# The first piece of the small operands issued by ScalarE, and image 1 issued behind image 0

## The chip, the cores and the metric

The kernel runs on the 8 cores of one Trainium2 chip. Each core works by itself on its share of the batch. The time of a run is the device time of the slowest core, in microseconds. A profile is one execution, recorded on all cores; its page shows the slowest of them.

## What is computed

The input is a batch of 16 images of 256 channels and 16 x 16 pixels. Two blocks follow each other, each with a residual connection:

```python
x = x + conv_ref(ln_c(x), ...)          # normalised over channels, then deformable attention
t = to_tokens(x)
t = t + ffn_ref(ln_t(t), ...)           # normalised per token, then a soft mixture of experts
x = from_tokens(t, x)
```

The first block normalises x over its channels, with a gain and an offset per channel, and cuts each image into 4 patches of 8 x 8. In each patch it forms queries with 8 grouped projections, and from them, with a 6 x 6 depthwise convolution of stride 4, a GELU and a tanh, the offsets at which keys and values are sampled bilinearly from the patch. A small network of two hidden layers turns the log-scaled distance of each query to each sampled position into a bias on the attention scores; softmax, values and an output projection follow. The second block computes logits of every token against 1024 slots, a softmax over tokens or experts for dispatch and one over all slots for combine, and a hidden layer of 1024 with GELU between w1 and w2.

## The kernel before

Each of the 8 cores takes two images (`IMAGES = 2`), called image 0 and image 1, of 256 tokens (2 tiles of 128). The host only lays the operands out. All small weights and constants of both blocks lie in one array in memory, `small`, of 128 rows and `WIDTH` columns, and are copied into one tile, `cols`, in four pieces. The columns are ordered by first use: `FOR_QUERIES` ends the first piece (the identity for transposes, gain and offset by channel, wq, the convolution's taps: 425 columns, 212.5 KB), `FOR_BIAS` the second (602.5 KB), `FOR_SAMPLES` the third (842.5 KB), the rest is the fourth (385 KB).

The program is one block with a hand-written list of instructions for each engine; order on an engine is the order of its list, and between engines semaphores are waited for. All loads are issued by SyncE (SP), one after the other and nearly all ahead of any wait: image 0 (line 304, semaphore `x_loaded`), the first piece of the small operands (305, `early`), image 1 (306, `x1_loaded`), the second piece (307, `for_bias`), the third (308, `for_samples`), the slot embeddings (309), the fourth piece (310, `late`), w1 (311). w2 follows when w1 has been split (314), and the stores wait for the results.

The start of the work runs as follows.

- VectorE, `norm()`: `statistics(0)` waits for `x_loaded`, then `variance(0)`, then `statistics(1)`, which waits for `x1_loaded`, then `normed(0)`, `variance(1)`, `normed(1)`. Each `normed(m)` waits for an inverse square root from GpSimd, `norm_rstd(m)` (line 326).
- GpSimd: memsets, `norm_rstd(0)`, `norm_rstd(1)`, then `bias_weights()` (line 363), which waits for `for_bias`, and further preparation of the bias network.
- TensorE: `keep_clock(10)`, ten matmuls on a blank tile whose result nobody reads, then a wait for `early`, then `normed_channels(0)` and `(1)` (transposes of the normalised tokens, line 1272), `queries(0)` and `(1)` (1281), `keep_clock(6)`, `offsets()` (1289).
- ScalarE: `load_table(ACT.Gelu, 0)`, which waits for a memset of `warm` by GpSimd and applies a GELU to one column of it so that the function's table is loaded (line 945); `normed(0)` and `(1)` (952), which wait for the transposes and for `early`; `queries` (940), `offset_gelu()` (962).
- VectorE again: `offset_conv(0)` and `(1)` (522, 528), the products and sums of the convolution. `offset_gelu` writes `off_act`, and from it come the positions and sampling weights.

`early` is waited for by TensorE ahead of `normed_channels(0)`, by ScalarE in `normed`, and by GpSimd in `bias_row()`. VectorE's `offset_conv` reads columns of the same piece after `q_ready`, which lies behind those waits.

Later, TensorE works through the bias network, the attention and both images' mixtures of experts in an order written out by hand, almost without a gap.

Of the kernel before, what the change touches and what calls it, by code (L numbers as in the profile page):

```python
# [70 lines left out]
def _columns(widths):  # L71
    at = 0
    for name, width in widths:
        COLS[name] = (at, at + width)
        at += width
    return at
# [13 lines left out]
FOR_QUERIES = _columns(_FOR_QUERIES)  # L90
# [58 lines left out]
def program(nc, x, small, w1, w2, slot_embeds, out):  # L149

    TERMS = ((0, 0), (1, 0), (0, 1))
    with ExitStack() as scope:
        def sem(name):
            return scope.enter_context(nc.semaphore(name))

        def sb(name, shape, dt=F32, within=scope):
            return within.enter_context(nc.sbuf_tensor(name, shape, dt))
# [5 lines left out]
        cols = sb("small_operands", [P, WIDTH])  # L163

        def col(name):
            first, end = COLS[name]
            return cols[:, first:end]
# [101 lines left out]
        g = type("Signals", (), {n: sem(n) for n in names.split()})  # L269
# [30 lines left out]
        with nc.Block() as block:  # L300

            @block.sync
            def _(sp):
                sp.dma_start(xs[:, 0:TILES], x[0].rearrange("t p d -> p t d")).then_inc(g.x_loaded, 16)
                sp.dma_start(cols[:, 0:FOR_QUERIES], small[:, 0:FOR_QUERIES]).then_inc(g.early, 16)
                sp.dma_start(xs[:, TILES:TT], x[1].rearrange("t p d -> p t d")).then_inc(g.x1_loaded, 16)
                sp.dma_start(cols[:, FOR_QUERIES:FOR_BIAS], small[:, FOR_QUERIES:FOR_BIAS]).then_inc(g.for_bias, 16)
                sp.dma_start(cols[:, FOR_BIAS:FOR_SAMPLES], small[:, FOR_BIAS:FOR_SAMPLES]).then_inc(g.for_samples, 16)
                sp.dma_start(se_n, slot_embeds.rearrange("(e p) d -> p e d", p=P)).then_inc(g.se_got, 16)
                sp.dma_start(cols[:, FOR_SAMPLES:WIDTH], small[:, FOR_SAMPLES:WIDTH]).then_inc(g.late, 16)  # L310
                sp.dma_start(w1_in, w1.rearrange("(h p) f -> p h f", p=P)).then_inc(g.w1_got, 16)

                sp.wait_ge(g.w1_split, HALVES)
                sp.dma_start(w2_in, w2.rearrange("(f p) d -> p f d", p=P)).then_inc(g.w2_got, 16)
                for n in range(TT):
                    sp.wait_ge(g.y_ready, n + 1)
                    sp.dma_start(out[n // TILES, n % TILES], xs[:, n]).then_inc(g.stored, 16)
                sp.wait_ge(g.stored, 16 * TT)
# [619 lines left out]
            def _(act):  # L938
# [3 lines left out]
                def load_table(function, i):  # L942

                    act.wait_ge(g.warm_ready, 1)
                    act.activation(warm[:, i + 1:i + 2], warm[:, 0:1], function)

                def normed(m):
                    act.wait_ge(g.xnT_ready, m + 1)
                    act.wait_ge(g.early, 16)
                    for h in range(HALVES):  # L950
                        part = slice(h * TOK, (h + 1) * TOK)
                        act.activation(xn_ch[:, m, part], ps_normed[m][:, part], ACT.Identity,
                                       bias=col("ln_b_ch")[:, h:h + 1], scale=col("ln_g_ch")[:, h:h + 1])\
                            .then_inc(g.xn_ch_ready, 1)
# [155 lines left out]
                def slot_embeds_high(n):  # L1110
# [3 lines left out]
                    copy(se_p[0][:, d, half * BANK:(half + 1) * BANK], ring_bank("seT", 0, n)[:],  # L1114
                         scale=col("gamma_slot")[:, d:d + 1]).then_inc(g.se_hi_done, 1)

                load_table(ACT.Gelu, 0)
                normed(0)
                normed(1)
# [619 lines left out]
```

## Time and profile before

| what | us |
|---|---|
| time, median of 3 runs | 211.77 |
| lowest and highest of them | 211.09, 212.22 |
| time of the profiled execution | 211.3 |
| its span on the slowest core (core 2) | 209.5 |
| spans of all cores | 206.9 to 209.5 |
| issue to landing: images, 256 KB each (median) | 4.9 |
| issue to landing: first piece, 212.5 KB | 4.5 |

The span runs from the first to the last instruction of a core; the time of the execution holds what lies around it too. The profile names engines PE (TensorE; PEld its weight loads), DVE (VectorE), ACT (ScalarE), POOL (GpSimd) and SP (SyncE), and lines by L and a number. The figures in square brackets behind a row are the engine's idle time ahead of it and what ended it. PEclk is the share of TensorE's full clock that was granted.

### The profile page before, as it was taken

The numbers are of one execution on the slowest core, as the hardware profiler recorded it, in microseconds if no ns is written. First come the engines' busy times: TensorE is split into PE (matmuls) and PEld (weight loads), VectorE is DVE, ScalarE is ACT, GpSimd is POOL, SyncE is SP. The second block draws the span as 40 slices with busy tenths as digits, with TensorE's granted clock in tenths as the row PEclk, the third lists the DMA queues.
The fourth block names the chain that finished last, engine by engine and source line by source line (L and its number), as shares of the span: only waits on it lengthen the run. The fifth ranks groups of instructions, "written<-read, shape, count | busy, mean of one in ns | idle before, by whom it ended". The sixth has DMA issues, their size and how long they took to land.

```text
span 209.5 us, 3124 instructions; the slowest of 8 cores (206.9 to 209.5 us)
## 1 busy us (share of the span) xinstructions
PE 194.2 (93%) x1165; PEld 162.9 (78%) x1165; DVE 118.0 (56%) x233; ACT 95.1 (45%) x189; POOL 80.6 (38%) x79
## 2 busy tenths in 40 slices
PE   7256999999999999989999999999999999999994
PEld 5133678677677886879889887889899888999994
DVE  2449862889989799657714627909661212222251
ACT  2041777655465379752332517597630331312240
POOL 2196229947246100442742404004170333444400
PEclk9958599999999999999999999999999999999999
DMA  5997000051000000000000000000001000000001
GB/s 120 274 270 218 20 0 3 0 150 55 0 0 0 0 3 0 0 2 3 2 0 3 2 0 0 3 0 0 0 3 50 0 3 0 0 0 3 0 0 50
DMA packets 4062, 6.48 MB, mean 31 GB/s; under 512 B 208, under 2 KB 3408, under 8 KB 4048
## 3 DMA queue, kind: packets, MB, share of 16 engines
q1 hardware_dynamic: 4048, 6.29, 10.8%
q8 instruction: 9, 0.15, 0.3%
q14 instruction: 5, 0.04, 0.1%
HBM read 5.76 MB, written 0.52 MB: 30 GB/s over the span
## 4 chain that ended last, share of the span: by engine, by line
PE 77%; DVE 9%; DMA 3%; ACT 3%; POOL 3%; issue 2%; SPq 0%; ACTq 0%; DVEq 0%; POOLq 0%
PE bank L1255 58%; PE bank L1371 4%; DMA xs<-x 3%; PE bank L1455 2%; PE bank L1446 2%; PE bank L1368 2%; PE bank L1266 2%; DVE h L522 1%; DVE xn_tok L489 1%; PE bank L1436 1%; DVE xn_f L698 1%; POOL disp_hi L347 1%; PE bank L1297 1%; PE bank L1354 1%; DVE bias L630 1%
## 5 line engine op out<-in xcount | busy, mean ns | idle before, releaser
L357 POOL TENSOR_TENSOR hidden_lo<-h_f,hidden_hi 128x512 fp32r<-128x512 f32 x32 | 41.5, 1298 | 80.8 <-DVE hidden_hi L777 80.8
L777 DVE CAST hidden_hi<-h_f 128x512 fp32r<-128x512 f32 x32 | 21.5, 674 | 48.4 <-ACT h_f L1086 48.2
L1086 ACT ACTIVATE h_f<-bank,col_rec 128x512 f32<-128x512 f32 x32 | 21.8, 689 | 53.0 <-PE bank L1255 51.4
L1255 PE MATMUL bank<-comb_hi,hidden_hi 128*128 128x256 f32 x128 | 36.9, 288 | 0.7 <-issue 0.7
L1255 PE MATMUL bank<-comb_lo,hidden_hi 128*128 128x256 f32 x128 | 36.2, 283 | 0.0
L1255 PE MATMUL bank<-comb_hi,hidden_lo 128*128 128x256 f32 x128 | 36.2, 283 | 0.0
L1255 PE MATMUL bank<-z_hi,disp_hi 128*128 128x512 f32 x64 | 25.8, 403 | 0.3 <-issue 0.3
L1255 PEld LDWEIGHTS bank<-comb_hi,hidden_hi 128*128 128x128 f32 x128 | 24.4, 191 | 1.1 <-POOL hidden_lo L357 0.9
L1255 PE MATMUL bank<-z_hi,disp_lo 128*128 128x512 f32 x64 | 25.2, 393 | 0.0
L1255 PE MATMUL bank<-z_lo,disp_hi 128*128 128x512 f32 x64 | 25.2, 393 | 0.0
L1255 PEld LDWEIGHTS bank<-comb_hi,hidden_lo 128*128 128x128 f32 x128 | 24.5, 191 | 0.2
L1255 PEld LDWEIGHTS bank<-comb_lo,hidden_hi 128*128 128x128 f32 x128 | 24.5, 191 | 0.0
L1371 PE MATMUL bank<-small_operands,h 128*128 128x128 f32 x128 | 18.5, 288 | 0.0
L1371 PEld LDWEIGHTS bank<-small_operands,h 128*128 128x128 f32 x128 | 15.5, 191 | 3.9 <-issue 3.9
L339 POOL TENSOR_TENSOR h<-h,small_operands 128x512 f32<-128x512 f32 x11 | 12.0, 1101 | 10.3 <-ACT h L1003 10.3
L1266 PE MATMUL bank<-blank 128*128 128x512 f32 x33 | 13.2, 552 | 1.5 <-POOL blank L427 1.5
L1255 PEld LDWEIGHTS bank<-z_hi,disp_hi 128*128 128x128 f32 x64 | 12.0, 188 | 3.1 <-issue 0.7
L1255 PEld LDWEIGHTS bank<-z_lo,disp_hi 128*128 128x128 f32 x64 | 12.0, 187 | 2.8
L1255 PEld LDWEIGHTS bank<-z_hi,disp_lo 128*128 128x128 f32 x64 | 12.1, 188 | 2.1
L630 DVE TENSOR_REDUCE bias<-h 128x8 f32<-128x512 f32 x16 | 10.3, 675 | 4.7 <-POOL h L339 4.7
L997 ACT ACTIVATE h<-bank,small_operands 128x512 f32<-128x512 f32 x16 | 11.0, 684 | 3.1 <-PE bank L1350 1.9
L1266 PEld LDWEIGHTS bank<-blank 128*128 128x128 f32 x33 | 8.6, 273 | 4.1 <-POOL blank L427 1.5
(175 smaller groups left out, 374.6 us busy)
## 6 DMA issues: line engine op xcount, KB each, us to landing
w_in<-w SPq DMA_DIRECT2D x2, 1024.0 KB, 11.8
logits<-slot_embeds SPq DMA_DIRECT2D x1, 1024.0 KB, 17.0
small_operands<-small SPq DMA_DIRECT2D x1, 842.5 KB, 11.1
small_operands<-small SPq DMA_DIRECT2D x1, 602.5 KB, 9.0
xs<-x SPq DMA_DIRECT2D x2, 256.0 KB, 4.9
out<-xs SPq DMA_DIRECT2D x4, 128.0 KB, 1.7
small_operands<-small SPq DMA_DIRECT2D x1, 385.0 KB, 17.5
small_operands<-small SPq DMA_DIRECT2D x1, 212.5 KB, 4.5
```

What stands on the lines that cost most here:

```text
L339: pool.tensor_tensor(buf, buf, col("cpb_w3").unsqueeze(1).broadcast_to([P, KEYS, P]), ALU.mult)\
L357: pool.tensor_tensor(lo, h_f[:, i % 2], hi.bitcast(F32), ALU.subtract).then_inc(g.h_lo_ready, 1)
L630: dve.tensor_reduce(bias[:, TILES * m + t, :, 2 * pair:2 * pair + 2], h2[:, n % H2_BUFS].rearrange("p (j i m) -> p j i m", j=KEYS, i=2), a ...
L777: dve.tensor_copy(h_p[s % 2][0][:, fh * BANK:(fh + 1) * BANK], h_f[:, i % 2]).then_inc(g.h_hi_ready, 1)
L997: act.activation(h1[:, n % 2], ps_pre[n % 2], ACT.Relu, bias=col("cpb_b1")).then_inc(g.h1_ready, 1)
L1086: act.activation(h_f[:, i % 2], ring_bank("up", p, i)[:], ACT.Gelu, scale=col_rec[:, p, i // 2:i // 2 + 1])\
L1255: last = pe.matmul(ps, stationary[u], moving[v], start=first and i == 0 and j == 0, stop=final and i == len(steps) - 1 and j == len(TERMS) ...
L1266: pe.matmul((ring[RING_BANKS - 1] if bank is None else bank)[:], blank[:, 0:P], blank[:], start=True, stop=True)
L1368: pe.matmul(ps.rearrange("p (j m) -> p j m", m=P), b2_sum[:], b2_rows[:].unsqueeze(1).broadcast_to([BLOCK, KEYS, P]), start=True, stop=False)
L1371: last = pe.matmul(ps[:, tile(j)], h1[:, n % 2, tile(j)], col("cpb_w2"), start=False, stop=j == KEYS - 1)
L1446: last = pe.transpose(ps[:, tile(e)], dispT[:, 4 * half + e, tile(t)], ident)
L1455: last = pe.transpose(ps[:, e * TOK + t * P:e * TOK + (t + 1) * P], logits[:, t, tile(2 * k + e)], ident)
```

## The change

The issue of the first piece of the small operands is taken out of SP's list, where it stood between the two images, and put at the head of ScalarE's list, ahead of its first table load. It signals the same semaphore, `early`, and moves the same bytes; no wait is added or removed. SP's list now has image 1 second, and all its later issues one place earlier. ScalarE issues no other transfer.

```diff
--- before.py
+++ after.py
@@ -302,7 +302,6 @@
             @block.sync
             def _(sp):
                 sp.dma_start(xs[:, 0:TILES], x[0].rearrange("t p d -> p t d")).then_inc(g.x_loaded, 16)
-                sp.dma_start(cols[:, 0:FOR_QUERIES], small[:, 0:FOR_QUERIES]).then_inc(g.early, 16)
                 sp.dma_start(xs[:, TILES:TT], x[1].rearrange("t p d -> p t d")).then_inc(g.x1_loaded, 16)
                 sp.dma_start(cols[:, FOR_QUERIES:FOR_BIAS], small[:, FOR_QUERIES:FOR_BIAS]).then_inc(g.for_bias, 16)
                 sp.dma_start(cols[:, FOR_BIAS:FOR_SAMPLES], small[:, FOR_BIAS:FOR_SAMPLES]).then_inc(g.for_samples, 16)
@@ -1114,6 +1113,7 @@
                     copy(se_p[0][:, d, half * BANK:(half + 1) * BANK], ring_bank("seT", 0, n)[:],
                          scale=col("gamma_slot")[:, d:d + 1]).then_inc(g.se_hi_done, 1)
 
+                act.dma_start(cols[:, 0:FOR_QUERIES], small[:, 0:FOR_QUERIES]).then_inc(g.early, 16)
                 load_table(ACT.Gelu, 0)
                 normed(0)
                 normed(1)
```

## Rows read from the trace of the kernel before

**Rows 1.** Spans and mean granted TensorE clock of the cores.

```profile
core 2: 209.5 us, clock 0.967
...
core 4: 206.9 us, clock 0.984
...
core 7: 209.4 us, clock 0.967
```

**Rows 2.** The page of core 2: the chain that ended last, by engine.

```profile
PE 77%; DVE 9%; DMA 3%; ACT 3%; POOL 3%; issue 2%; SPq 0%; ACTq 0%; DVEq 0%; POOLq 0%
```

**Rows 3.** Chain that ended last, core 2: start us, us, what.

```profile
1.72 6.50 DMA xs<-x
...
19.70 0.33 ACT off_act L962
```

**Rows 4.** Timeline of core 2: start us, us, engine, line, what.

```profile
0.72 1.28 ACT L945 ACT_TABLE_LOAD   x1 [0.72 <-PEq L1724]
...
0.73 0.43 SPq L304 DMA_DIRECT2D xs<-x  x1
...
1.21 0.45 SPq L305 DMA_DIRECT2D small_operands<-small  x1
...
1.72 0.43 SPq L306 DMA_DIRECT2D xs<-x  x1
...
2.18 0.47 SPq L307 DMA_DIRECT2D small_operands<-small  x1
...
3.99 0.75 DVE L476 BATCH_NORM_STATS2 stats<-xs 128x6 f32<-128x256 f32 x2 [3.99 <-DMA xs<-x]
...
5.52 0.17 DVE L483 TENSOR_SCALAR vv<-mv 128x2 f32<-128x2 f32 x1
...
8.24 0.75 DVE L476 BATCH_NORM_STATS2 stats<-xs 128x6 f32<-128x256 f32 x2 [2.55 <-DMA xs<-x]
...
9.42 0.46 PEld L1272 LDWEIGHTS bank<-small_operands,xn_tok 128*128 128x128 f32 x4 [4.00 <-issue]
...
10.16 1.02 ACT L952 ACTIVATE xn_ch<-bank,small_operands 128x256 f32<-128x256 f32 x2 [7.94 <-PE bank L1272]
...
11.25 2.13 DVE L489 TENSOR_SCALAR xn_tok<-xs,mv,rstd 128x256 f32<-128x256 f32 x2 [0.82 <-POOL rstd L326]
11.28 0.61 POOL L363 CAST cpb_w<-small_operands 128x512 fp32r<-128x512 f32 x1
...
15.64 2.03 DVE L522 TENSOR_TENSOR h<-q,small_operands 128x100 f32<-128x100 f32 x4 [2.26 <-ACT q L940]
```

**Rows 5.** Stretches of core 2: busy us, PEclk, DMA share, GB/s.

```profile
2.00:3.00 1.00, 1.00 (x4) 0.71 (x4) 0.00 (x0) 0.21 (x2) 0.00 (x0) 1.00 0.92 260
3.00:4.00 1.00, 1.00 (x4) 0.81 (x3) 0.01 (x1) 0.00 (x0) 0.00 (x0) 1.00 1.01 209
4.00:5.00 1.00, 1.00 (x4) 0.80 (x3) 0.96 (x4) 0.00 (x0) 0.00 (x0) 1.00 0.93 114
```

**Rows 6.** The page, DMA issues: KB each, us from issue to landing.

```profile
small_operands<-small SPq DMA_DIRECT2D x1, 602.5 KB, 9.0
...
small_operands<-small SPq DMA_DIRECT2D x1, 212.5 KB, 4.5
```

**Rows 7.** Timeline of core 7.

```profile
8.13 0.75 DVE L476 BATCH_NORM_STATS2 stats<-xs 128x6 f32<-128x256 f32 x2 [2.46 <-DMA xs<-x]
...
11.14 0.74 DVE L489 TENSOR_SCALAR xn_tok<-xs,mv,rstd 128x256 f32<-128x256 f32 x2 [0.81 <-POOL rstd L326]
...
14.24 2.95 DVE L522 TENSOR_TENSOR h<-q,small_operands 128x100 f32<-128x100 f32 x4 [2.36 <-ACT q L940]
...
19.43 0.32 ACT L962 ACTIVATE off_act<-conv_sum,small_operands 128x32 f32<-128x32 f32 x1 [4.12 <-DVE conv_sum L528]
```

**Rows 8.** Stretch 20 to 27 us: core 2, then core 4.

```profile
20.00:27.00 7.00, 6.73 (x16) 5.01 (x17) 5.84 (x13) 4.09 (x8) 2.15 (x2) 0.52 0.08 33
...
20.00:27.00 7.00, 5.84 (x27) 3.92 (x25) 6.66 (x13) 6.08 (x13) 3.24 (x2) 1.00 0.03 12
```

## The prediction

> **What bounds the kernel now.** I read the spans of the cores first, because the time is that of the slowest: cores 2 and 7, at 209.5 and 209.4 us, against 206.9 for core 4 [rows 1]. The page comes next: TensorE holds 77% of the chain that ended last [rows 2]. So whatever is cut from a stretch in which TensorE is already full has to be TensorE work, while a microsecond cut before it is full moves all that follows. The chain in order of time shows such a stretch at the start: it runs through SP's issues, then through 6.50 us of the transfer of image 1, from 1.72 to 8.21, and from there through VectorE, GpSimd and TensorE to `off_act` at 19.70 [rows 3]. Nothing in that chain hangs on the second issue's transfer, the 212.5 KB of small operands.
>
> The timeline says why image 1, and not image 0, sets the pace. Image 0 is there at 3.99, when its statistics begin, and `variance(0)` ends at 5.52 + 0.17 = 5.69. But VectorE's list has `statistics(1)` ahead of `normed(0)`; it sits until 8.24, and TensorE's first transposes (9.42) and ScalarE's first `normed` (10.16) follow from that [rows 4]. The start of the statistics of image 1 to the start of `off_act` is 19.70 - 8.24 = 11.46 us, and from there to the end is 209.5 - 19.70 = 189.8.
>
> **The change, part by part.**
>
> *SP loses one issue.* SP's issues start at 0.73, 1.21, 1.72 and 2.18; each takes 0.43 to 0.47 us and the next begins some 0.5 later [rows 4]. Image 1 is now issued at 1.21 instead of 1.72: 0.51 earlier. Everything behind it on SP (the bias operands, the sampling operands, slot embeddings, the rest, w1) is issued up to 0.5 earlier too. No consumer of those transfers is on the chain in this stretch, except in the way told below.
>
> *Does 0.51 earlier at the issue become 0.51 earlier at the landing?* This is the open price. Between 2 and 5 us the 16 DMA engines are 0.92 to 1.01 busy [rows 5], so what orders the landings is the work ahead in the engines and not the issue alone. Image 0 (256 KB), the small piece (212.5 KB) and image 1 (256 KB) land 3.26, 4.5 and 6.5 us after their issues, thus at 3.99, 5.7 and 8.2 [rows 3, 4, 6]. The small piece isn't removed. Issued by ScalarE at about 0.72 it competes with image 0 from the first packet on, and the engines have 724.5 KB to move for the two images and the piece, as before. Lower bound of the gain: 0, if the piece still goes ahead of image 1 in full and the engines are the limit. Upper bound: image 1 takes the piece's place in the order. The piece landed at 5.7; image 1 has 43.5 KB (44.5 thousand bytes) more, at 114 to 209 GB/s 0.2 to 0.4 us, so about 6.0, which is 2.2 us earlier. A loss can't be excluded either and is the third rival. I take one issue slot, 0.5 us, because the rate at 3 to 5 us is far under that of 2 to 3 (209 and 114 against 260 GB/s) while the engines count as busy: they wait for packets there, and work that is queued 0.5 earlier on a second queue has waits to fill.
>
> Beside that row stands a rule of the Trainium skill, "DMA: Bandwidth & Descriptors", section "Issuing engines are not separate DMA queues": transfers started by different engines end up on the same 16 DMA engines and interleave, and starting them from several engines saves only the sequencer's issue time. By that rule the gain is the issue slot of 0.5 us or less, never the 2.2; by the row on the queue's place alone it could be anything up to 2.2. The busy shares of 0.92 to 1.01 agree with the first half of it.
>
> *ScalarE gains one issue,* ahead of its first table load. I bound its cost by SP's rows: 0.43 to 0.51 us. The table load starts at 0.72 and takes 1.28, until 2.00 [rows 4], with one activation of a single column behind it; afterwards it ends at about 2.5. What hides this is ScalarE's wait for the transposes until 10.16; without that cover it would cost its 0.5 in full. Cost 0.
>
> *The piece itself* may land earlier or later. TensorE is the first to wait for it, after 10 clock-keeping matmuls, and reads it at 9.42; it landed at 5.7. It may be 3.7 us late before it costs anything, less 0.5 once image 1 comes earlier. Cost 0.
>
> *Image 0* shares the engines with the piece. Its cover: `variance(0)` ends at 5.69, `statistics(1)` starts at 8.24. It may land 2.5 us late, at 6.5 [rows 4]. At 114 GB/s, the poorest of the rows, the whole piece takes 1.9 us, so image 0 at 5.9 at worst. Cost 0 as long as image 1 lands later than 1.7 us after image 0.
>
> *What an earlier image 1 collides with.* `normed(1)` takes 2.13 us for two instructions; GpSimd runs the bias weights beside it from 11.28, after its `rstd(1)` and after the bias operands, landed at 2.18 + 9.0 = 11.2 [rows 4, 6]. On core 7 the weights didn't run beside it: `normed(1)` takes 0.74 there, but the first four products of the convolution 2.95 instead of 2.03. From the statistics to `off_act` it is 19.43 - 8.13 = 11.30 us on core 7 against 11.46 [rows 4, 7]. So an image that moves ahead of the bias operands gives back most of what it saves by an overlap elsewhere. I take 0.1, bounds 0 and 0.4.
>
> Nothing behind `off_act` waits for a transfer that is late: the stretch 20 to 27 has a DMA share of 0.03 and 0.08 [rows 8]. Sum: 0.5 + 0.1 = 0.6 us. The profiled execution took 211.3 us, 1.8 beyond its span; 211.3 - 0.6 = 210.7. It lies 0.47 under the median of the three runs, so against the median I forecast **211.2 us**, 0.3% faster. A measurement of this kernel tells about 0.5% (1.06 us) from no change.
>
> **The granted clock** adds noise of that size. In 20 to 27 us core 2 was granted 0.52 of full speed, so mostly the lower level of 1.2 GHz, and core 4 1.00, the 2.4 GHz [rows 8]. The slowest core had the late image and the low clock both. The gap of TensorE ahead of `off_act` moves with the image as a whole, so I expect no sign from this.
>
> **The rivals.**
>
> *No gain* (the change doesn't do what it says). The piece's packets take turns with the images' and are still all ahead of image 1's last; image 1 lands at 8.2 again. For it: busy shares near 1 from 2 us on. Against: the drop to 114 GB/s, which is no engine at its limit. Time 211.8. The Trainium skill's same page, section "Queues, rings and completion order", says that each engine goes round its queues packet by packet; with 128 rows of the piece against 512 of the two images the piece would be through first, which is this case.
>
> *Image 1 leaves the piece behind.* If the stalls of 3 to 5 us belong to the piece, and a second queue lets the images pass them, image 1 lands 1 to 2.2 us earlier. For it: image 0, with nothing beside it, took 3.26 us for 256 KB, and image 1 took 6.5 for as much. Against: image 1 also had image 0 ahead of it. Middle 1.5: 210.3.
>
> *Slower: the piece disturbs both images.* Image 0 was issued alone and drained at 260 GB/s. If from the start the engines alternate with the small rows and run at the 114 GB/s of 4 to 5 us for the piece's 212.5 KB, that is 1.9 us; less the slot 0.5, image 1 lands 1.4 later, at 9.6. Its place is the wait of `statistics(1)`; it decides once image 1 lands after 9.3. Time 213.2. Against it: the same packets were ahead of image 1 before.
>
> **How the numbers follow.** One slot, 0 to 1 us gained: 0.38. No gain: 0.22. Image 1 well ahead: 0.28. Slower: 0.12. The first two lie within 0.5%; of the third I leave a little inside it and take as much from the first, which gives faster 0.28, same 0.60, slower 0.12. The range runs from 210.0 (gain of 1.8, most of the third case) to 212.7 (a loss of 0.9, part of the fourth).
>
> **What would show it.** In the profile after: image 1's wait ends at 7.5 to 8.0 on core 2 and its issue starts near 1.2 (right), or at 8.2 (no gain) or before 7 (well ahead); image 0's statistics start after 4.2 but before 6.5; the table load starts near 1.2 and nothing waits for it; TensorE doesn't wait for the piece; from the statistics of image 1 to `off_act` 11.1 to 11.5 us. I am wrong if image 1's landing moves by over 1 us either way, if `statistics(0)` comes so late that the wait for image 1 vanishes, or if the end doesn't follow the landing.

## The result and the profile after

The changed kernel takes 212.07 us (median of 20 runs) against 211.17 of the kernel before (20 runs): ratio 1.0042, 95% interval 1.0025 to 1.0059. It is slower by 0.9 us, where 0.3% faster was forecast. Two of the 20 runs of the changed kernel (226.7 and 228.9 us) had cores at a lower granted clock; the ratios leave such runs out.

The spans of the cores, in the profiled execution, are 207.9 to 210.3 us; before they were 206.9 to 209.5 [rows 1]. Two views of the kernel after show where that starts. First, its page: DMA queues (packets, MB, share), and two of the issues (KB, us to landing).

```profile
q1 hardware_dynamic: 3904, 6.07, 9.6%
q10 hardware_dynamic: 144, 0.22, 1.0%
...
xs<-x SPq DMA_DIRECT2D x2, 256.0 KB, 7.5
...
small_operands<-small ACTq DMA_DIRECT2D x1, 212.5 KB, 5.3
```

The piece is now on a hardware queue of its own, q10. Before, everything of the kernel was on q1. The two images need 7.5 us on average from issue to landing, where it was 4.9. The timeline of the slowest core, core 4, answers to [rows 4]:

```profile
0.72 0.41 ACTq L1116 DMA_DIRECT2D small_operands<-small  x1
...
0.73 0.44 SPq L304 DMA_DIRECT2D xs<-x  x1
...
1.17 1.28 ACT L944 ACT_TABLE_LOAD   x1 [1.17 <-PEq L1724]
1.22 0.46 SPq L305 DMA_DIRECT2D xs<-x  x1
...
7.65 0.75 DVE L475 BATCH_NORM_STATS2 stats<-xs 128x6 f32<-128x256 f32 x2 [7.65 <-DMA xs<-x]
...
9.36 0.75 DVE L475 BATCH_NORM_STATS2 stats<-xs 128x6 f32<-128x256 f32 x2
...
12.51 1.06 DVE L488 TENSOR_SCALAR xn_tok<-xs,mv,rstd 128x256 f32<-128x256 f32 x2 [0.81 <-POOL rstd L325]
```

Image 1 is issued at 1.22, half a microsecond earlier, as intended. But image 0's statistics, which began at 3.99 on core 2 before, begin at 7.65: the transfer of image 0 took 6.9 us where it took 3.26. Its variance then occupies VectorE until 9.34. The statistics of image 1 have no wait shown in front of them any more. On this core image 1 was late as well, though: it landed at 9.33, just as VectorE came free. The chain that ended last has these two pieces (start us, us, what):

```profile
0.73 6.90 DMA xs<-x
...
20.59 0.33 ACT off_act L961
```

It used to begin with 6.50 us of image 1 [rows 3]; now it begins with image 0. Core 3 shows what a late image 0 does by itself. There image 1 was issued at 1.22 and landed 6.5 us later, at 7.7, but its statistics start at 8.61, exactly 1.60 behind those of image 0:

```profile
7.01 0.75 DVE L475 BATCH_NORM_STATS2 stats<-xs 128x6 f32<-128x256 f32 x2 [7.01 <-DMA xs<-x]
...
8.61 0.74 DVE L475 BATCH_NORM_STATS2 stats<-xs 128x6 f32<-128x256 f32 x2
...
11.88 2.02 DVE L488 TENSOR_SCALAR xn_tok<-xs,mv,rstd 128x256 f32<-128x256 f32 x2 [0.82 <-POOL rstd L325]
```

The DMA engines, core 4, in the stretches of [rows 5] (the last two columns are DMA share and GB/s):

```profile
2.00:3.00 1.00, 1.00 (x4) 0.71 (x3) 0.00 (x0) 0.65 (x2) 0.00 (x0) 1.00 0.76 101
3.00:4.00 1.00, 1.00 (x4) 0.81 (x3) 0.00 (x0) 0.00 (x0) 0.00 (x0) 1.00 1.11 113
4.00:5.00 1.00, 1.00 (x4) 0.79 (x3) 0.00 (x0) 0.00 (x0) 0.00 (x0) 1.00 0.80 179
```

The same core in the kernel before:

```profile
2.00:3.00 1.00, 1.00 (x4) 0.71 (x3) 0.00 (x0) 0.20 (x2) 0.00 (x0) 1.00 1.04 277
3.00:4.00 1.00, 1.00 (x4) 0.81 (x3) 0.41 (x2) 0.00 (x0) 0.00 (x0) 1.00 1.27 143
4.00:5.00 1.00, 1.00 (x4) 0.79 (x3) 0.90 (x7) 0.00 (x0) 0.00 (x0) 1.00 0.72 112
```

Only the first of these stretches is much poorer. Over the eight cores the mean rate in the four stretches from 2 to 6 us was 252, 187, 103 and 167 GB/s before and 116, 194, 247 and 237 in the change. Up to 6 us the changed kernel has moved more, 809 thousand bytes against 724. So the images are not late because the engines moved too little in all, but because of what they moved first.

The packets of the trace tell the two transfers apart, since a row of an image is a packet of 1024 bytes and a row of the piece one of 1700. Before, 237 of image 0's 256 rows had begun at 3.0 us (mean of the cores) and all of them on seven cores at 3.5. In the change the piece's first packet started at 1.74 to 1.85 and image 0's only at 2.14 to 2.57 (before: 1.77 to 2.03). At 3.0 us, 66 of the piece's 128 rows had begun and 18 of the images'; at 4.0 us 112 and 131.

The end is late too. A transfer raises its semaphore in 16 steps, as its parts arrive, and the last one is the landing. The twelfth part of image 0 came at 5.54 in the mean (3.45 before), the sixteenth at 7.07 (3.79 before). On core 7 twelve parts of image 0 were there by 4.82, and the last four came at 6.28, 6.49, 6.92 and 7.70; the piece's last four had come 0.5 us ahead of them, at 5.83, 6.01, 6.46 and 7.22.

The table gives all kernels of this study. Columns 2 to 7 are means over the 8 cores of the one profiled execution of each, in us: when `statistics(0)` starts (image 0 has landed), when image 1 and the piece land, when `statistics(1)` starts, when `off_act` starts, and from there to the end. Then the slowest core's span, and the ratio to the kernel before with its interval, from 6 to 20 runs each. Each ratio goes by runs of the kernel before taken beside those of the kernel. Their medians were 210.8 to 211.2, so kernels are best compared by their ratios.

| kernel | stat. 0 | image 1 | piece | stat. 1 | off_act | to end | slowest | ratio |
|---|---|---|---|---|---|---|---|---|
| before | 3.8 | 7.7 | 6.1 | 7.7 | 19.0 | 189.05 | 209.5 | 1 |
| the change | 7.1 | 8.45 | 6.15 | 8.9 | 20.4 | 188.96 | 210.3 | 1.0042 (1.0025 to 1.0059) |
| SP: images, piece | 4.1 | 4.9 | 8.0 | 5.7 | 17.9 | 189.04 | 207.5 | 0.9937 (0.9913 to 0.9961) |
| SP: piece, images | 6.1 | 7.4 | 5.25 | 7.8 | 19.3 | 188.92 | 208.9 | 1.0027 (1.0008 to 1.0045) |
| before, normed(0) first | 3.8 | 7.9 | 5.6 | 7.9 | 18.8 | 189.21 | 208.6 | 0.9991 (0.9972 to 1.0009) |
| change, table load first | 7.1 | 8.4 | 7.2 | 8.7 | 20.3 | 189.13 | 210.5 | 1.0066 (1.0043 to 1.0088) |
| image 1 on ScalarE | 4.8 | 5.4 | 7.6 | 6.4 | 18.0 | 188.92 | 208.1 | 0.9970 (0.9953 to 0.9987) |
| piece by ScalarE after image 0 | 3.7 | 5.3 | 13.6 | 5.5 | 20.3 | 188.27 | 210.0 | 1.0012 (1.0000 to 1.0024) |
| change, piece in own array | 5.3 | 6.8 | 5.05 | 7.0 | 18.6 | 188.78 | 208.1 | 0.9981 (0.9970 to 0.9992) |
| change, half the piece | 5.3 | 6.3 | 7.3 | 6.9 | 18.4 | 189.34 | 209.7 | 0.9988 (0.9970 to 1.0005) |
| images, piece in own array | 3.9 | 4.7 | 7.1 | 5.5 | 17.3 | 189.74 | 207.4 | 0.9927 (0.9912 to 0.9941) |
| same, 2 KB pitch | 3.7 | 4.8 | 7.1 | 5.3 | 17.2 | 189.86 | 207.4 | 0.9925 (0.9902 to 0.9948) |
| same (1700 B pitch), 12 matmuls | 3.75 | 5.2 | 7.0 | 5.5 | 17.25 | 188.99 | 207.7 | 0.9924 (0.9900 to 0.9948) |
| same, 12 matmuls, normed(0) first | 3.7 | 4.8 | 7.2 | 6.8 | 17.6 | 188.65 | 207.8 | 0.9943 (0.9920 to 0.9965) |

The sum for the change, from the first two rows of the table: `statistics(1)` starts 1.21 us later (8.94 against 7.72). Of this 0.75 is image 1's own landing (8.45 against 7.70), and 0.46 is the wait for `variance(0)`. The stretch to `off_act` grew by 0.20 and the rest shrank by 0.10. That makes 1.31, the difference of the mean spans (209.38 and 208.07). The slowest core, which sets the time, lost 0.8, and the medians say 0.9.

### The profile page after: what moved, and what is told of

The parts are those of the page before. It is cut to its first block, busy times and chain, and to the rows that moved or that the text cites. A ratio compares the mean times of both kernels' runs of the same rounds, so it can differ in the third digit from the quotient of the medians.

```text
span 210.3 us, 3124 instructions; the slowest of 8 cores (207.9 to 210.3 us)
## 1 busy us (share of the span) xinstructions
PE 194.5 (92%) x1165; PEld 163.3 (78%) x1165; DVE 117.8 (56%) x233; ACT 95.0 (45%) x189; POOL 81.4 (39%) x79
## 4 chain that ended last, share of the span: by engine, by line
PE 77%; DVE 9%; POOL 3%; DMA 3%; ACT 3%; issue 3%; ACTq 0%; DVEq 0%; POOLq 0%
PE bank L1255 58%; PE bank L1371 4%; DMA xs<-x 3%; DVE h L521 2%; PE bank L1455 2%; PE bank L1446 2%; PE bank L1368 2%; PE bank L1266 2%; PE bank L1436 1%; DVE xn_f L697 1%; POOL disp_hi L346 1%; PE bank L1297 1%; DVE bias L629 1%; PE bank L1354 1%; PE bank L1393 1%
## 6 DMA issues: line engine op xcount, KB each, us to landing
small_operands<-small ACTq DMA_DIRECT2D x1, 212.5 KB, 5.3
```

## The experiments

After the result there were two theories. A: the piece, which starts together with image 0 on a second queue, keeps image 0 (and so image 1) from getting through. Against it: using a second queue costs in itself, or bytes ahead of image 0 are enough.

### Only the order: image 0, image 1, piece, all on SP

```diff
                 sp.dma_start(xs[:, 0:TILES], x[0].rearrange("t p d -> p t d")).then_inc(g.x_loaded, 16)
-                sp.dma_start(cols[:, 0:FOR_QUERIES], small[:, 0:FOR_QUERIES]).then_inc(g.early, 16)
                 sp.dma_start(xs[:, TILES:TT], x[1].rearrange("t p d -> p t d")).then_inc(g.x1_loaded, 16)
+                sp.dma_start(cols[:, 0:FOR_QUERIES], small[:, 0:FOR_QUERIES]).then_inc(g.early, 16)
```

> Only the order changes: image 0, image 1, then the piece, all on SP. Theory A (in the change, the piece's own queue starts together with image 0, image 0 lands at about 7 instead of 4, and variance(0) becomes the late one): image 0 lands at 3.5 to 4.2 again, image 1 at 6 to 7, the piece at 7 to 7.6, still ahead of its reader; 0.5 to 1.2 us faster than before. Rival B (the transfers slow down from 3 to 6 us whatever is in front, so that image 1 gains no more than its issue slot): image 1 lands at 7.2 or later, within 0.5 us of before. Rival C (image 1 ahead of the piece is what costs, since the piece is then late for TensorE): slower than before by about 0.9 us, with a wait for the piece at the transposes.

Measured: 209.47 us, ratio 0.9937. Image 0 at 4.1, and image 1 lands at 4.9, not 6 to 7. The timeline of core 6:

```profile
3.54 0.75 DVE L476 BATCH_NORM_STATS2 stats<-xs 128x6 f32<-128x256 f32 x2 [3.54 <-DMA xs<-x]
...
5.14 0.74 DVE L476 BATCH_NORM_STATS2 stats<-xs 128x6 f32<-128x256 f32 x2
...
6.05 0.73 DVE L489 TENSOR_SCALAR xn_tok<-xs,mv,rstd 128x256 f32<-128x256 f32 x2 [0.16 <-POOL rstd L326]
...
8.41 0.74 DVE L489 TENSOR_SCALAR xn_tok<-xs,mv,rstd 128x256 f32<-128x256 f32 x2 [0.81 <-POOL rstd L326]
```

What follows: image 1 right behind image 0 is worth having. It lands 2.8 us earlier, beyond the prediction's upper bound of 2.2, and the kernel is 0.6% or 1.3 us faster. The second image needs 0.85 us once nothing slow is in front of it. It was the piece that made it take 3.9 (3.8 to 7.7). VectorE's own work now sets the start of `statistics(1)` on seven of the eight cores. The piece lands at 8.0, 1.9 later than before, and costs part of the gain back: `off_act` follows `statistics(1)` after 12.2 us instead of 11.3. Theory A stands. Rival B falls, and so does C: TensorE does wait for the piece (until 8.95 on core 6), but the kernel is faster all the same.

### The piece first, one queue

```diff
-                sp.dma_start(xs[:, 0:TILES], x[0].rearrange("t p d -> p t d")).then_inc(g.x_loaded, 16)
                 sp.dma_start(cols[:, 0:FOR_QUERIES], small[:, 0:FOR_QUERIES]).then_inc(g.early, 16)
+                sp.dma_start(xs[:, 0:TILES], x[0].rearrange("t p d -> p t d")).then_inc(g.x_loaded, 16)
                 sp.dma_start(xs[:, TILES:TT], x[1].rearrange("t p d -> p t d")).then_inc(g.x1_loaded, 16)
```

> One queue, with the piece ahead of both images. Theory A (taking turns between two queues is what stretches image 0): image 0 lands near 5 to 5.8, variance(0) ends before image 1 lands, and the time is that of before within 0.4 us. Rival E (bytes ahead of image 0 are enough, the second queue has no part in it): image 0 lands at 6.5 or later, and the kernel is 0.7 to 1.2 us slower, like the change.

Measured: 1.0027. This lies between the two expectations. Image 0 lands at 6.0, so the bytes ahead of it cost 2.2 of the 3.3 us that it loses in the change. With the second queue it is 7.1: the queue adds 1.0. Image 1 lands at 7.4, which is 0.3 earlier than in the kernel before, and still the kernel is a little slower. Core 4 shows why. Image 1 landed there at 6.92, but `statistics(1)` starts at 7.85, again 1.60 behind `statistics(0)` with no wait:

```profile
6.25 0.76 DVE L476 BATCH_NORM_STATS2 stats<-xs 128x6 f32<-128x256 f32 x2 [6.25 <-DMA xs<-x]
...
7.85 0.75 DVE L476 BATCH_NORM_STATS2 stats<-xs 128x6 f32<-128x256 f32 x2
```

This shows that a late image 0 costs time by itself: in the mean `statistics(1)` starts 0.44 us behind the landing of image 1. Beside the kernel before that leaves it 0.1 later, and the stretch from there to `off_act` is 0.2 longer.

### The change with the table load ahead of the issue

```diff
-                act.dma_start(cols[:, 0:FOR_QUERIES], small[:, 0:FOR_QUERIES]).then_inc(g.early, 16)
                 load_table(ACT.Gelu, 0)
+                act.dma_start(cols[:, 0:FOR_QUERIES], small[:, 0:FOR_QUERIES]).then_inc(g.early, 16)
```

> The change with the piece's issue moved behind the first table load and its activation: it starts near 2.3 us instead of 0.72, so that image 0 has the engines for itself. Theory A (the common start with image 0 costs): image 0 lands near 4, no slower than before, by up to 0.8 us faster. Rival D (a second queue as such costs, whenever it is used, since engines that serve two queues move less): still 0.5 to 1 us slower than before, image 1 at 8.5 or later.

Measured: 1.0066, as slow as the change. It doesn't decide between the theories, because its premise failed. The issue doesn't wait for the table load (core 2):

```profile
0.72 1.28 ACT L944 ACT_TABLE_LOAD   x1 [0.72 <-PEq L1724]
...
0.73 0.42 SPq L304 DMA_DIRECT2D xs<-x  x1
...
0.86 0.38 ACTq L1117 DMA_DIRECT2D small_operands<-small  x1
```

The issue is at 0.86, 0.14 later than in the change, and not at 2.3. So this is the change once more, with the piece a little behind image 0 instead of beside it. Image 0 lands at 7.0 again. On seven of the eight cores it lands 0.16 to 0.19 us ahead of the piece, on the eighth 0.40: the two come to an end together. The order of the first rows was another one here: at 3.0 us 140 of the images' rows had begun and 20 of the piece's. Image 0 was no earlier for it.

### normed(0) ahead of statistics(1), loads untouched

```diff
                     variance(0)
-                    statistics(1)
                     normed(0)
+                    statistics(1)
```

> The kernel before with normed(0) ahead of statistics(1) in VectorE's list, loads untouched. If the wait for image 1 sets the end of this stretch, the 0.64 us of normed(0) between statistics(1) and variance(1) leave the path: 0.4 to 0.7 us faster than before, and off_act starts 10.7 to 10.9 us after image 1's statistics instead of 11.1 to 11.5. If something else sets it: no change.

Measured: 0.9991 (0.9972 to 1.0009), no clear difference, where 0.4 to 0.7 us were expected. The stretch from `statistics(1)` to `off_act` shrank from 11.29 to 10.88, as expected. But image 1 landed 0.16 later in this execution and from `off_act` to the end it took 0.16 more, so 0.1 is left in the mean span. The interval reaches from a gain of 0.6 us to a loss of 0.2: a gain of 0.4 in one stretch is below what these runs can show.

### Image 1 on ScalarE's queue

```diff
                 sp.dma_start(xs[:, 0:TILES], x[0].rearrange("t p d -> p t d")).then_inc(g.x_loaded, 16)
                 sp.dma_start(cols[:, 0:FOR_QUERIES], small[:, 0:FOR_QUERIES]).then_inc(g.early, 16)
-                sp.dma_start(xs[:, TILES:TT], x[1].rearrange("t p d -> p t d")).then_inc(g.x1_loaded, 16)
...
+                act.dma_start(xs[:, TILES:TT], x[1].rearrange("t p d -> p t d")).then_inc(g.x1_loaded, 16)
                 load_table(ACT.Gelu, 0)
```

> Image 1 is issued by ScalarE at the start, SP issues image 0 and then the piece. Theory A' (what stretches an image is taking turns with the piece's slow rows): both images land at 4.5 to 5.5, most of it ahead of the piece, and the time is that of the order image 0, image 1, piece on SP, 0.4 to 0.7% under before. Rival D (two queues at once cost in themselves): images at 6 or later, no faster than before.

Measured: 0.9970. Images at 4.75 and 5.4 on average, within the window; the gain of 0.3% is less than the 0.4 to 0.7% expected. Two queues from the start with 1 KB rows on both cost image 0 1.0 us, not 3.3. On four cores the images land as with SP alone (image 0 at 3.95 to 4.4), on four at 5.1 to 5.7. So both hold a part: a second queue costs something on some cores, and what stands in it decides how much.

### The piece by ScalarE once image 0 is there

SP's issue of the piece is gone, as in the change.

```diff
                 load_table(ACT.Gelu, 0)
+                act.wait_ge(g.x_loaded, 16)
+                act.dma_start(cols[:, 0:FOR_QUERIES], small[:, 0:FOR_QUERIES]).then_inc(g.early, 16)
```

> ScalarE issues the piece as in the change, but only after image 0 has landed. Theory A' (the piece must not be under way together with an image): image 0 lands at 3.6 to 4.2, image 1 at 4.5 to 5.5, the piece at 7 to 8.5, taking turns with the bias operands; 0.4 to 0.7% faster than before, as with the same order on SP. Rival D (using the second queue costs whenever it is used): image 1 at 7 or later, or the piece after 9.5, no faster than before.

Measured: 1.0012. Both images land early, at 3.6 and 5.3, as theory A says. The rest was missed: the piece lands at 13.6, and the kernel is no faster. That is the second sign that had been named for rival D, a cost of the second queue whenever it is used. The images show no such cost here; only the piece comes late. Core 6, its issue and, from the DMA view, its KB and us to landing, then the TensorE rows that wait for it:

```profile
3.69 0.38 ACTq L1118 DMA_DIRECT2D small_operands<-small  x1
```

```profile
small_operands<-small ACTq DMA_DIRECT2D x1, 212.5 KB, 10.6
```

```profile
14.30 1.57 PEld L1273 LDWEIGHTS bank<-small_operands,xn_tok 128*128 128x128 f32 x8 [8.89 <-DMA small_operands<-small]
14.30 1.97 PE L1273 MATMUL bank<-small_operands,xn_tok 128*128 128x128 f32 x8 [8.17 <-DMA small_operands<-small]
```

Issued at 3.69 from an otherwise empty queue, it took 10.6 us, behind what SP had issued by then; its first packet started at 7.81. A queue of its own gave it no early turn. The arrival at 14.3 pushed `off_act` to 20.3, which is 1.3 later than before, but the remaining stretch was 0.8 shorter (188.27), and the time hardly moved.

### The change with the piece in an array of its own

```diff
-                act.dma_start(cols[:, 0:FOR_QUERIES], small[:, 0:FOR_QUERIES]).then_inc(g.early, 16)
+                act.dma_start(cols[:, 0:FOR_QUERIES], first).then_inc(g.early, 16)
...
+        "first": np.ascontiguousarray(small_operands(a)[:, 0:FOR_QUERIES]),
```

> The change with the piece read from an array of its own. Theory F (scattered rows are the slow ones): image 0 lands before 5.5 and image 1 before 7, at least 1 us faster than the change. Rival G (the scatter has no part in it): image 0 near 7, image 1 near 8.5, the change's time within 0.4 us.

Measured: 0.9981, which is 0.6%, or 1.3 us, under the change's ratio. Image 0 lands at 5.3 on average, image 1 at 6.8, so theory F holds: where the piece's rows lie (16,340 bytes apart in `small`, or one behind the other) makes 1.8 us of image 0's delay of 3.3. On seven cores image 0 lands 0.17 to 0.20 us behind the piece, once more the two together.

### Half of the piece on ScalarE's queue

```diff
-                act.dma_start(cols[:, 0:FOR_QUERIES], small[:, 0:FOR_QUERIES]).then_inc(g.early, 16)
+                act.dma_start(cols[:, 0:HALF], small[:, 0:HALF]).then_inc(g.early, 16)
...
                 sp.dma_start(xs[:, TILES:TT], x[1].rearrange("t p d -> p t d")).then_inc(g.x1_loaded, 16)
+                sp.dma_start(cols[:, HALF:FOR_QUERIES], small[:, HALF:FOR_QUERIES]).then_inc(g.early, 16)
```

`HALF` is 212 columns, and the waits for `early` are for 32.

> The dose: ScalarE issues only columns 0 to 211 of the piece (106 KB) at the start, SP issues image 0, image 1, then the other half. Theory H (an engine works its two queues in turn, so image 0 is through only when what stands in the second queue is through): image 0 lands with the half piece, near 5.2 to 5.8, image 1 near 6 to 6.8, the time 0.2 to 0.5% under before. Rival D (using two queues from the start costs a fixed amount): image 0 near 7 as in the change, slower than before.

Measured: 0.9988 (0.9970 to 1.0005), a little less than the expected gain and not clear of none. The dose is clear: image 0 lands at 3.8 with nothing, 5.2 with 106 KB, 7.1 with 212.5 KB in the second queue, image 1 at 4.9 (with the piece third), 6.3 and 8.45. One core (7) had image 0 at 6.8 and a span of 209.7, and it sets the time. Core 5, the fastest:

```profile
4.30 0.75 DVE L479 BATCH_NORM_STATS2 stats<-xs 128x6 f32<-128x256 f32 x2 [4.30 <-DMA xs<-x]
...
6.21 0.75 DVE L479 BATCH_NORM_STATS2 stats<-xs 128x6 f32<-128x256 f32 x2 [0.22 <-DMA xs<-x]
```

### Towards a better kernel: four runs with the piece third

The order images, piece on SP, with the piece read from an array of its own (edit as above, but issued by SP in third place):

> The order image 0, image 1, piece on SP again, with the piece read from an array of its own, where its 128 rows of 1700 bytes lie one behind the other instead of 16.7 KB apart. Theory F (its rows are slow to read because they lie scattered in the large array): the piece lands within 1.5 us of image 1, at 6 to 6.8, and off_act comes up to 1 us earlier than in the run with this order alone. Rival G (the length of the rows, or the load on the memory at that time, makes it slow): the piece lands near 8, no difference to that run.

Measured: 0.9927. The piece lands at 7.1 instead of 8.0, `off_act` 0.6 earlier. It is still 2.4 us behind image 1, where 1.5 at most was expected, though it has fewer bytes. The scatter was part of its slowness and not all of it. (The rows lie 16,340 bytes apart, not 16.7 KB.) The intervals of 0.9927 and 0.9937 overlap, so no gain in time is shown.

With rows at a pitch of 2048 bytes (`first[:, 0:FOR_QUERIES]` of an array 512 columns wide):

> Image 0, image 1, piece on SP, with the piece's 1700 byte rows in an own array at a pitch of 2048 bytes. If starts on odd addresses make the rows slow: the piece lands 1.3 us or less behind image 1, near 6, against 7.1 with a pitch of 1700. If not: 7 or later, the same time within 0.3 us.

Measured: 0.9925, the piece at 7.1 again. Where rows start has no part in it that these runs show.

With `keep_clock(12)` in place of `keep_clock(6)` behind the queries, and the piece in its own array of 1700 byte pitch:

> Image 0, image 1, piece from its own array on SP, and 12 instead of 6 clock-keeping matmuls behind queries(1). off_act came 0.6 us earlier in the run with 6 of them than with the piece in the large array, but from there to the end it took 189.7 instead of 189.0. Theory K (TensorE's idle stretch ahead of off_act drops the granted clock, which takes the gain back): granted clock between 18 and 26 us near 1.0, from off_act to the end 188.1 to 188.6, a further 0.3 to 0.6% faster. Rival (the clock falls anyway, or the matmuls delay the offsets): no faster than with 6.

Measured: 0.9924, no faster than with 6, where 0.3 to 0.6% more had been expected. Three cores (0, 1, 6) did what theory K says. Core 1 with 6 matmuls, and then core 1 with 12, in 20 to 26 us (clock third from the end):

```profile
20.00:26.00 6.00, 5.59 (x13) 4.45 (x14) 5.08 (x9) 3.34 (x7) 2.54 (x2) 0.50 0.04 17
```

```profile
20.00:26.00 6.00, 6.00 (x27) 4.19 (x28) 5.87 (x9) 5.10 (x14) 3.58 (x2) 1.00 0.03 10
```

At 1.00 (2.4 GHz) the way from `off_act` to the end was 188.1 us on these cores, at 0.50 (1.2 GHz) 189.9. But two others kept the low clock and took 189.9 and 190.05, and the slowest core sets the time. The mean span fell from 207.0 to 206.2, the slowest was 207.4 and 207.7.

With `normed(0)` ahead of `statistics(1)` on top of that:

> The run before it, with normed(0) ahead of statistics(1) on VectorE. With the images early the path ahead of normed(1) is variance(0), then statistics(1), normed(0), variance(1); normed(0) ahead of statistics(1) must wait for the first rstd on VectorE, about 0.8 us. Expected: no gain or a loss of up to 0.5 us beside the run before it; a gain of 0.3 us or more would say that the piece, and not VectorE, is what TensorE waits for.

Measured: 0.9943, no gain, as expected: `statistics(1)` waits behind `normed(0)` until 6.8.

The best kernels of the study are those with the piece third on SP: 209.25 to 209.65 us, 0.6 to 0.75% under the kernel before and about 1% under the changed one.

## Why the prediction was wrong

- *Image 1's issue 0.51 earlier*: right, 1.22 against 1.72.
- *One issue slot gained at the landing*: wrong in sign. It landed 0.75 later (8.45 against 7.70). The argument was that the engines had waits to fill with work from a second queue. Some were filled: in 4 to 6 us the mean rate rose from 103 and 167 to 247 and 237 GB/s. But in 2 to 3 us it fell from 252 to 116, and what was moved first was the piece. The last of the three transfers was through at 8.45, with one queue at 7.4 (piece first), 7.7 (before) and 8.0 (piece third).
- *Image 0 lands at 5.9 at worst, cost 0*: this is the step that failed first. It landed at 6.5 to 7.7. The bound took the piece's bytes at the poorest rate seen and added them to a landing of 3.99, as if image 0 landed once so many bytes were through. In the change the engines had moved 573 thousand bytes in the mean by 5.0 us, more than the 480 of image 0 and the piece together, and image 0 was not there until 7.07. It started 0.4 late, behind the piece's rows, and its landing is its last part: the engines that were done early went on to image 1 and, from 4.3 to 5.2 us on, to the bias operands, while the last parts of image 0 and of the piece were still on their way. The condition "image 1 more than 1.7 us after image 0" was the right one to name (the runs show 1.60), and it was broken on five of eight cores. It cost 0.46 us in the mean. The prediction had also named the sign, a wait for image 1 that vanishes.
- *The upper bound of 6.0 for an image 1 in the piece's place*: too cautious. With the order alone it landed at 4.9. The weighing of the two edits in the change was thus off on both sides: the order alone gives 0.6%, and the second queue takes it all back and 0.4% more.
- *ScalarE's issue, the table load, TensorE's wait for the piece at no cost*: right. The load begins at 1.17 and nothing waits for it; the piece lands at 6.15.
- *The overlap with the bias weights, 0.1 gained*: it went the other way by 0.2 (11.29 to 11.49 from `statistics(1)` to `off_act`). `normed(1)` took 2.02 beside GpSimd on seven cores, where before it took over 2 on five.
- *The clock without a sign*: right within these executions, 188.96 against 189.05.
- *The third rival*, the piece disturbing both images, came nearest, and had 0.12. It said rightly that image 0 would suffer from the start. Its price of 1.4 was too high: image 1 landed 0.75 later, and the kernel lost 0.9. It let the poor rate of 114 GB/s last for all of the piece, where the mean rate was that poor for one microsecond (116 in 2 to 3 us), and left out the wait for `variance(0)`. That it decides only once image 1 lands after 9.3 follows from no row; every later landing of image 1 was on the path. What should have raised its chance stood in the rows: image 0, alone, moved at 260 GB/s, and once the piece was under way it was 114. The mark returned wherever the piece got under way: 111 and 116 GB/s in 4 to 6 us with the piece third, 116 in 2 to 3 in the change. A transfer with that mark must not be started beside the one that is waited for.

The rule of the Trainium skill ("DMA: Bandwidth & Descriptors", "Issuing engines are not separate DMA queues") was weighed on the gain alone. Its saving of issue time was had, 0.5 us at the issue of image 1, and no more. Its other half, that transfers of two issuers interleave, is what image 0 paid for: 131 rows of the images and 112 of the piece at 4.0 us.

The turns by packet, which the same page of the Trainium skill states ("Queues, rings and completion order"), fit the change as well: the piece, with fewer rows, was through first (6.15), and image 0 after it (7.1). In the run with the table load first the piece's rows began later, and image 0 landed 0.2 ahead of it instead.

In the change the rows of image 0 themselves came late, as the packets show. In the two kernels whose pair lands 0.2 us apart, some parts may have been there with only their signal late; this stays open.

## What to carry to other kernels

Put first on one queue what is waited for first, and a slow transfer behind it: here image 1 takes 0.85 us behind image 0, and 3.9 with a piece of 212.5 KB in between. A second queue is not a place where a transfer is out of the way: what starts beside the transfer on the path delays it, and what starts late waits behind the first queue's backlog. When a transfer is moved, ask for each of its neighbours what lands later, and remember that a landing is the last of its parts: a sum of bytes over a rate put image 0 at 5.9, and its last part came at 6.5 to 7.7.

## What the runs showed of the hardware

- An issue on ScalarE's list right behind a table load is done during the load: 0.86 us, with the load running from 0.72 for 1.28.
- A transfer of 212.5 KB issued by ScalarE at 3.69 took 10.6 us while SP's backlog was under way, against 5.3 at the start.
- A piece of 128 rows of 1700 bytes landed 3.1 us behind image 1 when read from an array with rows 16,340 bytes apart, 2.4 with the rows one behind the other and 2.3 at a pitch of 2048 bytes; the 256 KB of image 1 in rows of 1 KB landed 0.8 behind image 0.
- Two transfers issued 0.01 us apart on two queues did not begin together: the piece's first packet started at 1.74 to 1.85 us, that of image 0 at 2.14 to 2.57, where it was 1.77 to 2.03 with nothing beside it.
- Earlier arrival of the operands isn't passed on in full: in the runs with `off_act` at 17.2 to 17.3 and 6 clock-keeping matmuls the stretch behind it took 189.7 to 189.9, with 19.0 it took 189.05, with 20.3 (the piece at 13.6) 188.27. It isn't a rule, as the change has 20.4 and 188.96. The granted clock in 20 to 27 us goes with it: over all cores of the 14 profiles, the 30 with 1.00 took 188.1 to 188.3 us from `off_act` to the end, and the 25 with 0.62 or less 189.7 to 190.1.
